# Four-head attention: products between score pairs, maxima spread over the units, partial sums and the division on GpSimd

## The diff under test

In convolution attention the score blocks of the two heads alternate. In four-head attention:

- `SHARED` names 3, 5 and 7 units of the chunks 1, 2 and 3. Their exponentials are added by GpSimd into one buffer, two adds or more per chunk (12 a quad), and TensorE takes the column sums of that buffer once per chunk, in place of the column sums of these 15 units.
- The products stand between the two pairs of scores in each unit that has column sums, or has no entry; in the others behind the second pair.
- Entries run 23 ahead, not 18. The phase BEFORE holds the three entries of chunk 0 alone; the other 33 entries of the first quad, and 23 of the second, are spread over the units of the first quad (`entry_plan`).
- The division's two adds and its product move from VectorE to GpSimd, the reciprocal stays on VectorE; the negation of the maxima moves from VectorE to ScalarE. The store of a chunk comes two units later.

The diff, without the changes to semaphores and to the order of the loads that follow from these:

```diff
@@ -478,13 +478,15 @@
                         await_drained(by_act, 0)
                     else:
                         needs(by_act, ("k", j))
-                    for h, out in enumerate(fill(("s", j, 0), ("s", j, 1))):
-                        rows = slice(64 * h, 64 * h + 64)
-                        for t in range(TT):
+                    outs = fill(("s", j, 0), ("s", j, 1))
+                    for t in range(TT):
+                        for h, out in enumerate(outs):
+                            rows = slice(64 * h, 64 * h + 64)
                             done = pe.matmul(
                                 out[:, tile(t)], qh[j % 2][rows, tile(t)], kh[j % 2][rows, tile(t)], start=True, stop=True
                             )
-                        done.then_inc(bank_filled, 1)
+                            if t == TT - 1:
+                                done.then_inc(bank_filled, 1)
 
                 def queries_and_keys(j):
...
-        AHEAD = ENTRIES // 2
-        TAIL = LAG + 3
-        NORM_STEPS = 2
-
-
-        SHARED = {0: (), 1: (), 2: (), 3: ()}
+        AHEAD = 23
+        TAIL = LAG + 5
+
+
+        SHARED = {0: (), 1: (0, 1, 3), 2: (0, 1, 3, 5, 7), 3: (0, 1, 3, 5, 7, 9, 11)}
         SHARED_UNITS = [units.index((c, j)) for c in range(QC) for j in SHARED[c]]
...
-
-        def entry_at(u):
-
-            if u not in slots:
-                return None
-            n = slots.index(u) + AHEAD
-            return divmod(n, ENTRIES)
-
+        BEFORE, FIRST, MIDDLE, LAST, AFTER = range(5)
         TURN_LAG = 2
-        TURN_AT = {}
-        for c in range(QC):
-            at = [u for u in slots if entry_at(u)[1] == last_entry[c]][0]
-            ahead, at = entry_at(at)[0], at + TURN_LAG
-            TURN_AT[c] = (ahead - at // UNITS, at % UNITS)
+
+        def entry_plan(phase):
+
+            if phase == MIDDLE:
+                return {u: [divmod(slots.index(u) + AHEAD, ENTRIES)] for u in slots}
+            if phase == LAST:
+                return {u: [(ahead, n) for ahead, n in of if not ahead] for u, of in entry_plan(MIDDLE).items()}
+            if phase == BEFORE:
+                return {n: [(1, n)] for n in range(last_entry[0] + 1)}
+            if phase == AFTER:
+                return {}
+            due = {}
+            for c in range(1, QC + 1):
+                own = [(0, n) for n in range(last_entry[c - 1] + 1, last_entry[c] + 1)] if c < QC else [(1, n) for n in range(AHEAD)]
+                start = first_unit[c - 1] - TURN_LAG if c > 1 else 0
+                units_of = range(start, first_unit[c] - TURN_LAG if c < QC else UNITS - TURN_LAG)
+                for n, u in enumerate(units_of):
+                    due[u] = own[len(own) * n // len(units_of) : len(own) * (n + 1) // len(units_of)]
+            return due
+
+        PLAN = {phase: entry_plan(phase) for phase in (BEFORE, FIRST, MIDDLE, LAST, AFTER)}
+
+        def entries_at(phase, u):
+
+            return PLAN[phase].get(u, [])
+
+        def turn_plan(phase):
+
+            found = {}
+            for u, of in PLAN[phase].items():
+                for ahead, n in of:
+                    if n in last_entry:
+                        found.setdefault(u if phase == BEFORE else min(u + TURN_LAG, UNITS - 1), []).append((ahead, last_entry.index(n)))
+            return found
+
+        TURNS = {phase: turn_plan(phase) for phase in (BEFORE, FIRST, MIDDLE, LAST, AFTER)}
...
@@ -1795,16 +1813,41 @@
                     other = shared
                 pool.tensor_tensor(shared[:], other[:], exps[u % KEPT][:], ALU.add).then_inc(share_added, 1)
 
+            def add_later(g, phase, back, c):
+
+                done = QC * (g - back) + c
+                pool.wait_ge(bank_drained, number(g, phase, ("sums", 0, c)) + 1)
+
+                wait_for(pool, chunk_out, done)
+                pool.tensor_tensor(denominator[:], turned_sums[:], later_count[c % 2][:], ALU.add)
+                pool.tensor_tensor(numerator[:], turned_out[:], later_part[c % 2][:], ALU.add).then_inc(numerators_ready, 1)
+
+            def normalise(g, back, c):
+
+                done = QC * (g - back) + c
+                pool.wait_ge(sums_inverted, done + 1)
+                pool.wait_ge(numerators_ready, done + 1)
+
+                wait_for(pool, stored[c % 2], 16 * (2 * (g - back) + c // 2))
+                pool.tensor_tensor(
+                    out[c % 2][:].rearrange("p t (h d) -> p t h d", h=QUAD),
+                    numerator[:].rearrange("p t (h d) -> p t h d", h=QUAD),
+                    over_sum[:].rearrange("p t (h a) -> p t h a", a=1).broadcast_to([P, TT, QUAD, B_DIM]), ALU.mult,
+                ).then_inc(chunk_out, 1)
+
             def at(e, g, u, phase):
-                if not scored(phase):
-                    return
-                if is_diagonal(u):
+                if scored(phase) and is_diagonal(u):
                     mask_diagonal(g, u, phase)
-                if u in SHARED_UNITS:
+                if scored(phase) and u in SHARED_UNITS:
                     add_share(g, u, phase)
-                for c in range(QC):
-                    if u == first_unit[c] + 3:
-                        weigh_later(g, c)
+                if scored(phase):
+                    for c in range(QC):
+                        if u == first_unit[c] + 3:
+                            weigh_later(g, c)
+                for c in ends_at(u, phase, LAG + 2):
+                    add_later(g, phase, int(u < LAG + 2), c)
...
@@ -1914,24 +1956,26 @@
                     add_columns(g, c, shared, CHUNK, False, False)
 
             def at(e, g, u, phase):
-                ahead, n = entry_at(u) or (0, None)
-                due = n is not None and ahead in quads_of(e, g, phase)
+                due = entries_at(phase, u)
                 ep, gp, up = lagged(e, g, u, phase, LAG)
                 back = u < LAG
+                summed = up is not None and (up not in SHARED_UNITS or flushes(up))
                 if scored(phase):
                     scores(g, u, phase, (0, 1))
-                if due:
+                for ahead, n in due[:1]:
                     entry(e, g, ahead, n)
-                elif up is not None:
+                if up is not None and (summed or not due):
                     products(ep, gp, up, phase, back)
                 if scored(phase):
                     scores(g, u, phase, (2, 3))
-                if due and up is not None:
+                if up is not None and not (summed or not due):
                     products(ep, gp, up, phase, back)
-                if up is not None:
+                if summed:
                     sums(gp, up)
-                for c in turns_at(u, phase):
-                    turn_peaks(g, phase, c)
+                for ahead, n in due[1:]:
+                    entry(e, g, ahead, n)
+                for ahead, c in turns_at(u, phase):
+                    turn_peaks(g, phase, ahead, c)
                 for c in ends_at(u, phase, LAG + 1):
                     turn_sums(g, phase, int(u < LAG + 1), c)
 
...
@@ -1946,9 +1990,16 @@
                 act.wait_ge(bank_filled, number(g, phase, use) + 1)
                 return pair_bank(phase, use)
 
-            def copy_peaks(g, phase, c):
-                q = g + TURN_AT[c][0]
-                bank = filled(g, phase, ("peaks", 0, c))
+            def negate_peaks(g, ahead, c):
+                q = g + ahead
+                act.wait_ge(peaks_taken, QC * q + c + 1)
+                act.activation(
+                    minus_peaks[:, c, :], peaks[:].rearrange("p h t -> p (h t)"), ACT.Copy, scale=-1.0
+                ).then_inc(peaks_negated, 1)
+
+            def copy_peaks(g, phase, ahead, c):
+                q = g + ahead
+                bank = filled(g, phase, ("peaks", ahead, c))
 
                 if c:
                     act.wait_ge(peak_row_loaded[c - 1], 16 * (q + 1))
...
@@ -2001,14 +2052,15 @@
             def at(e, g, u, phase):
                 _, gp, up = lagged(e, g, u, phase, LAG)
                 if scored(phase):
-                    if u in first_unit:
-                        weigh_later(g, first_unit.index(u))
                     exponentials(g, u, phase, range(QUAD))
+                    if u - 1 in first_unit:
+                        weigh_later(g, first_unit.index(u - 1))
                 if up in end_unit:
                     copy_out(gp, end_unit.index(up))
                     copy_sums(gp, end_unit.index(up))
-                for c in turns_at(u, phase):
-                    copy_peaks(g, phase, c)
+                for ahead, c in turns_at(u, phase):
...
@@ -2044,46 +2096,24 @@
 
             def finish_peaks(g, c):
                 dve.wait_ge(entry_taken, ENTRIES * g + last_entry[c] + 1)
+                wait_for(dve, peaks_negated, QC * g + c)
                 dve.tensor_reduce(peaks[:], piece_peaks[:, :, TT * c : TT * c + TT, :], AX.X, ALU.max).then_inc(peaks_taken, 1)
```

(98 more changed lines are left out.)

## The computation

```python
x = x + attn_a(layernorm(x))   # causal convolution to q, k, v; 8 heads of 64, softmax in blocks of 128 tokens
x = x + ffn(layernorm(x))      # routed: the best of 8 experts of rank 64
x = x + attn_b(layernorm(x))   # 16 heads of 32, whole sequence
x = x + ffn(layernorm(x))

def attn_b(x):                 # the step that most of the change acts on
    scores = einsum('bthd,bshd->bhts', q, k)
    scores = scores * tril(ones((T, T)))          # a product: masked places become 0, they stay in the softmax
    attn = softmax(scores / T ** 0.5, axis=-1)
    return einsum('bhts,bshd->bthd', attn, v) @ Wo
```

## Where the time went without the edit

| | us |
|---|---|
| time, median of 3 executions | 2854.07 (2850.44 to 2854.55) |
| time of the profiled execution | 2851.27 |
| its span in the profile | 2849.6 |
| busy: TensorE (PE) | 2570.5 (90%) |
| busy: VectorE (DVE) | 1505.8 (53%) |
| busy: ScalarE (ACT) | 1090.0 (38%) |
| busy: GpSimd (POOL) | 610.5 (21%) |

### Its profile

One profiled execution on the slowest core, in us unless ns is written; L12 is line 12 of the kernel. 1 busy time (PEld: TensorE's weight loads), 2 busy tenths in 40 slices (PEclk: granted clock), 3 DMA queues, 4 the chain that ended last, 5 costly groups with the idle time before them and its releaser, 6 DMA issues. The chain is left out here.

```text
span 2849.6 us, 42259 instructions
## 1 busy us (share of the span) xinstructions
PE 2570.5 (90%) x15264; PEld 1537.8 (54%) x15264; DVE 1505.8 (53%) x1898; ACT 1090.0 (38%) x2523; POOL 610.5 (21%) x452
## 2 busy tenths in 40 slices
PE   6999998699789999299999989999899999796999
PEld 5777776487667776133333333333333333375777
DVE  4555555567343322656565656665565653134764
ACT  3444544112022121055555545555455555311111
POOL 1334332123033331110202111111102021001321
PEclk9999999799989999589999989999899999898999
DMA  4111110333344444723423232323324120263242
GB/s 117 45 45 44 64 53 30 105 118 103 107 160 177 177 154 158 178 56 70 91 60 90 72 72 64 86 75 65 78 69 92 42 64 9 93 234 129 96 132 74
DMA packets 180904, 267.05 MB, mean 94 GB/s; under 512 B 11409, under 2 KB 67473, under 8 KB 180753
## 3 DMA queue, kind: packets, MB, share of 16 engines
q1 hardware_dynamic: 178576, 256.62, 30.6%
q0 software_dynamic: 2176, 8.39, 0.9%
HBM read 172.43 MB, written 92.27 MB: 93 GB/s over the span
## 5 line engine op out<-in xcount | busy, mean ns | idle before, releaser
L1989 ACT ACTIVATE exps_b<-banks_b 128x512 f32<-128x512 f32 (+3 forms) x1280 | 616.8, 532 | 448.3 <-PE banks_b L1871 427.5
L2027 DVE TENSOR_REDUCE piece_peaks_b<-banks_b 128x4 f32<-128x2048 f32 x192 | 440.3, 2293 | 333.0 <-PE banks_b L1835 332.5
L1871 PE MATMUL banks_b<-queries_b,keys_b 97*128 97x512 f32 (+3 forms) x1280 | 507.6, 452 | 48.0 <-ACT exps_b L1989 21.5
L1871 PEld LDWEIGHTS banks_b<-queries_b,keys_b 97*128 97x128 f32 x1280 | 219.8, 193 | 419.7 <-ACT exps_b L1989 221.8
L1778 POOL TENSOR_TENSOR exps_b<-exps_b,since_b 128x512 f32<-128x512 f32 x128 | 163.8, 1280 | 1098.0 <-ACT exps_b L1989 1098.0
L1890 PE MATMUL banks_b<-exps_b,values_b 128*32 128x512 f32 (+3 forms) x2560 | 311.5, 560 | 0.3 <-POOL exps_b L1778 0.2
L1901 PE MATMUL banks_b<-exps_b,ones_b 128*32 128x512 f32 (+3 forms) x2560 | 304.1, 548 | 0.0
L1835 PE MATMUL banks_b<-keys_high_b,queries_high_b 32*128 32x512 f32 (+3 forms) x1664 | 159.3, 424 | 76.0 <-DVE piece_peaks_b L2027 31.2
L1835 PEld LDWEIGHTS banks_b<-keys_high_b,queries_high_b 32*128 32x128 f32 x1664 | 74.6, 196 | 172.8 <-issue 87.8
L1901 PEld LDWEIGHTS banks_b<-exps_b,ones_b 128*32 128x32 f32 x2560 | 80.3, 114 | 145.9 <-issue 139.1
L1006 ACT ACTIVATE xT_high_e<-banks_e 128x512 fp32r<-128x512 f32 x64 | 34.4, 602 | 283.5 <-PE banks_e L202 283.4
(11 more groups left out here) (259 smaller groups left out, 4491.9 us busy)
## 6 DMA issues: line engine op xcount, KB each, us to landing
queries_b<-qT SPq DMA_DIRECT2D x96, 256.0 KB, 5.8
keys_b<-kT SPq DMA_DIRECT2D x96, 256.0 KB, 5.5
x_e<-x SPq DMA_DIRECT2D x16, 1024.0 KB, 6.0
result_e<-x SPq DMA_DIRECT2D x16, 1024.0 KB, 5.5
x_a<-x SPq DMA_DIRECT2D x8, 1024.0 KB, 7.9
result_a<-x SPq DMA_DIRECT2D x8, 1024.0 KB, 5.7
x<-result_a SPq DMA_DIRECT2D x8, 1024.0 KB, 4.3
x<-result_e SPq DMA_DIRECT2D x8, 1024.0 KB, 7.4
```

What stands on the lines that cost most here:

```text
L1871: pe.matmul(out[:, 0 : CHUNK - q0], keys[0 : ROWS + 1, j // TT, h, tile(j % TT)], queries[0 : ROWS + 1, c, h, q0:], start=True, stop=True, ...
L1989: act.activation(exps[u % KEPT][:, h, 0:width], bank[:, 0:width], ACT.Exp, scale=B_SCALE).then_inc(bank_drained, 1)
L2027: dve.tensor_reduce(piece_peaks[:, :, a, 3 + k], four, AX.X, ALU.max).then_inc(entry_taken, 1)
```

## Forecast, written ahead of the run

TensorE was taken to set the pace in four-head attention; 102 - 12 + 10 + 18 = 118 us off 2854 us gave 2736 us, between 2695 and 2790 us.

## Timing with the edit

Change in run time: +0.4%.

The changed kernel takes 2862.47 us (median of 7 executions, 2856.83 to 2873.95) against 2853.85 us before (median of 7): the ratio is 1.004, 95% interval 1.0022 to 1.0057. It is slower by 0.4%, where 4% faster was forecast. Its profiled execution took 2861.26 us, with a span of 2859.6 us, 10.0 us more than before.

A forecast was written before the change was run, and what follows sets the result against it.

The forecast's parts named there:

- The entries ahead of the first quad: Before and in four-head attention's first quad: three entries stay ahead, the quad takes 56; 45 us saved, 35 given back, net 10.
- The twelve column sums: Four-head attention: twelve full-width units per quad lose their column sums on TensorE, 1.07 us each, 102 us over eight quads.
- what goes to GpSimd is hidden if it is done in time: Four-head attention: GpSimd's adds, masks, weights and division, about 87 us a quad, fit within some 137 us for a quad.
- 12 us for late masks and hand-offs: Four-head attention: 12 us taken back for masks queued behind GpSimd's adds and thinner cover of the ScalarE hand-offs.
- The convolution's scores: Convolution attention: alternating heads use different row halves and could overlap; of 54.68 us half would be 27, 18 us counted.
- The way to the other side: Four-head attention: late adds make TensorE wait 2.3 us at each of 96, 221 us, giving about 2957 us; slower 0.05.

## Review

### Why the prediction was wrong

**Main cause.** The change does take TensorE's column sums away, but two choices of order that come with it hold up the chain that finds the maxima (the entries: products on TensorE, reduced by VectorE), and with it TensorE. So the kernel took 2862.5 us, 8.6 us more than before, where 118 us less were forecast. The entries pushed into the first quad, 56 in place of 36, cost 52.9 us in all: with the first quad's entries laid out as in the loop the kernel took 2809.6 us in place of 2862.5 us. The reciprocal of the division, which waits on VectorE for GpSimd's numerator and blocks the reductions behind it, cost 60.6 us: one unit later, the kernel took 2801.9 us. With both mended it took 2752.9 us, 3.6% under the kernel before: the two account for 109.6 of the 127 us by which the forecast missed.

**The entries ahead of the first quad.** The forecast was 45 us saved, 35 us given back, net 10 us faster; measured are 12.8 us saved (the first quad began 23.4 us earlier, less 10.6 us gained ahead of four-head attention) and 73.7 us given back, of which the sums that are gone hide some. The start could not move by 45 us: in the trace TensorE has done its three entries and then waits 32.7 us, to 1184.4 us, for the row of maxima, because its transfer is issued at 1176.5 us only, behind the loads of the first quad and of the next quad's keys in the same queue, though ScalarE had the row ready at 1152.0 us:

```profile
1151.75 0.27 ACT L2008 ACTIVATE minus_peaks_T_b<-banks_b 16x128 fp32r<-16x128 f32 x1 [0.47 <-PE banks_b L1893]
...
1171.18 4.28 SPq L1652 DMA_DIRECT2D keys_high_b<-kT  x4
...
1176.51 0.66 SPq L1708 DMA_DIRECT2D queries_b<-minus_peaks_T_b  x1
...
1184.39 1.19 PE L1913 MATMUL banks_b<-queries_b,keys_b 97*128 97x512 f32 x2 [32.67 <-DMA queries_b<-minus_peaks_T_b]
...
PE banks_b L1913 <- DMA queries_b<-minus_peaks_T_b: 32.7, 1, 32.7
```

What the first quad gives back was taken at less than half of its size. The forecast set 35 us for the 20 added entries, less than their 46 us of reductions (20 of 2.29 us), as if the chain could run beside the scores. But it was bunched, up to four entries a unit, and the scores stand behind the entries in TensorE's order: entry products and reductions took turns in rounds of 3.2 us, and TensorE sat idle for 1.25 to 2.40 us ahead of the second, third and fourth of them. The first quad had 46.7 us of idle TensorE (8.5 us before), and the idle time brought the second part of the price, which the sum lacked altogether: by the clock records of the trace TensorE was at its 1.2 GHz level in 132.6 us of these 232 us, against 24.0 us of 158.5 us before. With the loop's layout the first quad took 151.1 us, and TensorE, at a mean clock of 0.94 instead of 0.71, was busy 139.89 us in place of 185.31 us.

**The twelve column sums.** Their price fits. With both orders mended, a quad of the loop took 143.8 us against 157.2 us before, 13.4 us less; 12 sums of 1.07 us are 12.8 us. The step that failed was that what goes to GpSimd is hidden if it is done in time, which the forecast judged by GpSimd's load and by masks that queue behind adds. GpSimd had the time (89.5 us of work in a quad of 152 us), and in the loop no wait of TensorE for its adds or masks shows. But the wait that counted was one engine further: numerator late, reciprocal waits, the reductions of the maxima stand behind it on VectorE, TensorE waits for the bank, the clock falls. VectorE's waits for the numerator were 60.4 us in the loop, and of TensorE's 39.1 us of waits for reductions (27.6 and 11.5 us) 35.6 us, 18 waits of 1.5 to 2.5 us, come within 2.6 us of a reciprocal, three in each quad; the quads kept 5.2 us of a gain of 12.8 us. The forecast allowed 12 us for late masks and hand-offs in all eight quads; moving the reciprocal gave 9.1 us back in each of six.

**The convolution's scores.** Alternating the heads took their busy time from 54.68 to 38.74 us, 29% and not half, and four-head attention began 10.6 us earlier (8.8 to 12.2 us in the traces of the three other kernels that have this part), where 18 us were counted. The rest fits waits that had been covered, which is argued and not shown by a run: TensorE's for the low parts of `xT` and `mixT` rose from 4.4 to 9.8 us in that stage.

**The way to the other side** was priced at 2957 us by late adds that TensorE waits for. The change in itself did not do that; the sharing alone, put into the kernel before, took 2949.4 us, by another way: VectorE's small operations waited for the ends of GpSimd's adds. In the change the division's sums and the negation have left VectorE, so that none of these operations is there to be held, and with both orders mended the same adds ran in quads of 143.8 us: a part of the change to which the forecast gave no value.

**Open.** Neither the order of the products between the score pairs nor the division's move was run by itself beside the sums; the account of the loop (13.4 us gained, 12.8 us explained by the sums) would leave about 0.6 us a quad for both, which is argued and not shown. How the first quad would do with its 56 entries spread evenly, and its row of maxima loaded early, was not tried. VectorE had 137.68 us of work in that quad, nearly the 146.4 us that it took with 36 entries and the reciprocal moved, so by this estimate an even spread leaves little room.

### What to carry to other kernels

When work moves to a slower engine, follow each of its results to the engine that waits for it, and ask what stands behind that wait in that engine's order; an instruction of 0.25 us that comes 3.6 us too early can stop the engine that sets the pace. A chain between two engines that is pushed into a busy stretch must be counted by its rounds (3.2 us here), not by the busy time of one of them, and its idle gaps also by the clock that TensorE loses (0.71 on average against 0.94 here). And read the start of a stage for what else it waits for, before counting as a gain all that is taken out of it.

### What the runs showed of the hardware

GpSimd's adds held up small operations of VectorE: with the division left on VectorE, an add of 128x16 values took a median of 4.13 us instead of 0.17 us (23 of 32 began while GpSimd added 128x2048 values, and ended with that add), and the negation up to 3.62 us instead of 0.17 us (8 of 32); reductions beside these adds, from PSUM or from SBUF, kept their 2.29 us, and the GpSimd add its 4.56 us. The Trainium skill, "SBUF — State Buffer", section "Who interferes with whom", says that a VectorE instruction with two SBUF inputs contends with a GpSimd instruction that reads SBUF, that one such as `tensor_scalar` can contend in a mode that uses both ports, where whichever was issued first blocks the other for its whole length, and that `tensor_reduce` never contends on this chip. This case's traces agree: the add has two SBUF inputs, the held adds and negations began after the GpSimd add beside them and ended with it, and the reductions kept their time. In which mode the negation ran, no trace shows.

Short waits cost twice: in the loop a wait of TensorE of 2.54 us was followed by a stretch of 3.4 us at the 1.2 GHz level (granted clock 0.50), at whose start the products of a unit took 1.61 us instead of 1.07 us. In the six quads of the loop TensorE was at that level for 99.0 us, and with the reciprocal one unit later for 41.0 us.
